# Capsule routing on eight cores: twenty-one unread products of 512 columns between TensorE's stages

**Profile.** How to read it: one execution, slowest core, us unless ns; L and a number is a source line. 1 busy time by engine, 2 the same in 40 slices (tenths; PEclk the granted TensorE clock), 3 DMA queues, 4 the chain that set the end, 5 groups by cost and what they waited for, 6 DMA issues and landing times.

```text
span 120.2 us, 2626 instructions; the slowest of 8 cores (115.8 to 120.2 us)
## 1 busy us (share of the span) xinstructions
PE 78.0 (65%) x904; PEld 46.8 (39%) x904; DVE 43.6 (36%) x170; ACT 25.5 (21%) x78; POOL 48.3 (40%) x69
## 2 busy tenths in 40 slices
PE   0004997690503858596998898839969987669500
PEld 0004911150503627462678647713548242222000
DVE  1276040011212335176353677424572633304100
ACT  0243211210100223020040251011260416431300
POOL 0030666898889888899889200000000000000000
PEclk9999999855555555555555555555555799999965
DMA  2382971111110111101220499999600050445970
GB/s 55 80 260 48 269 199 31 41 42 44 42 44 23 46 44 44 49 22 44 49 45 23 113 245 225 301 300 325 233 0 5 11 216 5 155 153 203 193 144 11
DMA packets 6418, 13.17 MB, mean 110 GB/s; under 512 B 1264, under 2 KB 3056, under 8 KB 6400
## 3 DMA queue, kind: packets, MB, share of 16 engines
q1 hardware_dynamic: 5056, 9.65, 27.9%
q0 software_dynamic: 1056, 2.13, 6.9%
q10 hardware_dynamic: 288, 1.17, 3.2%
HBM read 9.75 MB, written 3.20 MB: 108 GB/s over the span
## 4 chain that ended last, share of the span: by engine, by line
POOL 29%; PE 25%; issue 19%; DVE 9%; DMA 8%; ACT 3%; DVEq 1%; SPq 0%; ACTq 0%; POOLq 0%
POOL exact L477 22%; POOL exact L472 7%; PE capsules_bank L901 7%; PE turned L901 7%; PE sums_bank L901 6%; DMA exact<-in_table,index 5%; PE logits_ps L901 5%; DMA seq<-in_seq 3%; DVE top L658 1%; DVE keys L660 1%; PE sums_bank L1011 1%; ACT squares L562 1%; ACT outst L592 1%; SPq L438 0%; DVE exact L701 0%
## 5 line engine op out<-in xcount | busy, mean ns | idle before, releaser
L477 POOL DMA_INDIRECT exact<-in_table,index x32 | 34.1, 1066 | 10.0 <-issue 5.5
L701 DVE TENSOR_TENSOR exact<-exact 128x512 f32<-128x512 f32 (+1 forms) x10 | 6.0, 595 | 22.6 <-POOL exact L472 22.6
L472 POOL TENSOR_TENSOR exact<-exact 128x128 f32<-128x128 f32 x32 | 13.0, 408 | 2.4 <-DMA exact<-in_table,index 1.8
L901 PE MATMUL turned<-tableT_sb,final 128*32 128x448 f32 (+1 forms) x112 | 13.2, 578 | 0.7 <-ACT final L586 0.6
L901 PE MATMUL sums_bank<-even_coef,exact 128*128 128x2 bf16 (+1 forms) x92 | 5.3, 182 | 11.8 <-DVE exact L701 11.1
L968 PE MATMUL turned<-ident,exact 128*128 128x128 bf16 x96 | 11.7, 309 | 1.3 <-DVE exact L701 1.3
L968 PEld LDWEIGHTS turned<-ident,exact 128*128 128x128 bf16 x96 | 9.5, 142 | 4.8 <-issue 4.6
L901 PEld LDWEIGHTS sums_bank<-even_coef,exact 128*128 128x128 bf16 (+1 forms) x92 | 4.9, 124 | 13.0 <-issue 13.0
L901 PE MATMUL logits_ps<-projT,partsT 128*128 128x24 bf16 x192 | 9.0, 218 | 0.6 <-ACT projT L572 0.6
L901 PEld LDWEIGHTS logits_ps<-projT,partsT 128*128 128x128 bf16 x192 | 8.7, 121 | 1.2 <-issue 1.1
L542 ACT COPY partsT<-turned 128x384 f32<-128x384 f32 x8 | 3.8, 473 | 20.7 <-PE turned L968 20.7
(11 more groups left out here) (116 smaller groups left out, 92.4 us busy)
## 6 DMA issues: line engine op xcount, KB each, us to landing
tableT_sb<-in_tableT SPq DMA_DIRECT2D x20, 312.5 KB, 7.8
scores<-outst SPq DMA_DIRECT2D x12, 224.0 KB, 3.1
params<-in_params ACTq DMA_DIRECT2D x1, 834.5 KB, 5.3
exact<-in_table,index POOLq DMA_INDIRECT x32, 2.7
scores<-outst SPq DMA_DIRECT2D x2, 218.5 KB, 3.7
consts<-in_consts ACTq DMA_DIRECT2D x1, 306.0 KB, 3.1
seq<-in_seq SPq DMA_DIRECT2D x2, 25.0 KB, 3.2
newest<-in_table,newest_index POOLq DMA_INDIRECT x1, 3.4
```

The costliest lines, as they stand in the source:

```text
L472: nc.gpsimd.tensor_tensor(exact[:, n, 1, :], exact[:, n, 0, :], high_half(exact[:, n, 0, :]), ALU.subtract).then_inc(rest_ready, 1)
L477: nc.gpsimd.indirect_dma_start(out=exact[:, n, 0, :], out_offset=None, in_=table, in_offset=bass.IndirectOffsetOnAxis(ap=index[:, g, t:t + ...
L701: nc.vector.tensor_tensor(exact[:, here, 2, :], exact[:, here, 1, :], high_half(exact[:, here, 1, :]), ALU.subtract).then_inc(low_ready, 1)
L901: return nc.tensor.matmul(out_, lhsT, rhs, start=start, stop=stop, skip_group_check=True)
```

**Timings so far.**

| what | value |
|---|---|
| time, three executions | 121.43, 121.62, 122.14 us, median 121.62 |
| the profiled execution | 121.84 us, slowest core's span 120.2 us |
| spans of the eight cores | 115.8 to 120.2 us |
| mean granted TensorE clock by core | 0.641 to 0.693 |
| PE busy | 78.0 us (65%), 904 matmuls |
| PEld busy | 46.8 us (39%) |
| DVE, ACT, POOL busy | 43.6, 25.5, 48.3 us |

**Task.**

```python
mask = (seq != 0)
u = emb_table[seq] @ s_w + s_b          # 512 users x 200 items x 4 capsules x 128
capsule_b = zeros(b, K, s)
for _ in range(3):
    capsule_b = where(mask == 0, -10000.0, capsule_b)
    c = softmax(capsule_b, axis=capsules)
    sv = einsum('bks,bksd->bkd', c, u)
    v = squash(sv)                       # n2 / (1 + n2) * s / n
    capsule_b = capsule_b + einsum('bksd,bkd->bks', u, v)
w = softmax(einsum('bd,bkd->bk', last_item, v))
final = einsum('bk,bkd->bd', w, v)
score = final @ emb_table.T              # 512 x 12500
```

**Change tried.** A new stage `fill:g.n` is read by TensorE alone. It issues n products (n is 1 in all 21 entries) of a 128x128 bf16 identity with 512 bf16 columns of the turned parts, into the logits bank of group g. Nothing reads the result: the next stage that uses the bank starts it anew. Ten entries name group 1's bank, which is idle until that group's first `spread_bias`; eleven name group 0's, idle after that group's last logits have been added. The waits ahead of a fill are for those conditions.

The entries stand behind these stages, in order. Group 1's bank: `turn_back:0.0`, `project:0.0`, `spread_factor:0.0`, `routes:0.0`, `capsules:0.1`, `turn_back:0.1`, `project:0.1`, `spread_factor:0.1` (with `first:1.4` ahead of it), `capsules:1.0`, `turn_back:1.0`. Group 0's bank: `spread_factor:1.0`, `project:1.0`, `routes:0.1`, `capsules:0.2`, `routes:1.0`, `capsules:1.1`, `turn_back:1.1`, `project:1.1`, `spread_factor:1.1`, `routes:1.1`, `capsules:1.2`.

```diff
 ...
-denominator:0.0 back_copy:0.0 inverse:0.0 factor:0.0 project:0.0 spread_factor:0.0 split_low:1.0 add_parts:0.0
 ...
+mid:0.0 low:0.0 spread_bias:0.0 square:0.0 turn_copy_odd:0.4 log:0.0 turn_back:0.0 fill:1.1 one_plus:0.0 length:0.0
+denominator:0.0 back_copy:0.0 inverse:0.0 factor:0.0 project:0.0 fill:1.1 spread_factor:0.0 fill:1.1 split_low:1.0
 ...
+                elif stage == "fill":
+
+                    if g == 0:
+                        pe.wait_ge(parts_added[g], STEPS - 1)
+                    else:
+                        pe.wait_ge(grams_copied, 4)
+                        for parity in range(2):
+                            pe.wait_ge(turn_copied[parity], 1)
+                    for _ in range(i):
+                        mm(logits_ps[g][:, :], ident16[:, :], partsT[:, 0:2, :, :].rearrange("d t i s -> d (t i s)")[:, 0:512], True, True)
                 elif stage == "match_sum":
```

More of the change, by code:

```diff
@@ L107 @@
 split_low:0.3 first:0.4 first:0.3 turn:0.3 sum:0.0 capsules:0.0 turn_copy_even:0.3 split_low:0.4 turn:0.4 high:0.0
-mid:0.0 low:0.0 spread_bias:0.0 square:0.0 turn_copy_odd:0.4 log:0.0 turn_back:0.0 one_plus:0.0 length:0.0
-denominator:0.0 back_copy:0.0 inverse:0.0 factor:0.0 project:0.0 spread_factor:0.0 split_low:1.0 add_parts:0.0
-first:1.0 turn:1.0 scale:0.0 peak:0.0 shift:0.0 exp:0.0 share_masked:0.0 total:0.0 turn_copy_even:1.0 invert:0.0
-coefs:0.0 coef_low:0.0 share_bias:0.1 turn_copy_odd:1.0 routes:0.0 split_low:1.1 first:1.1 sum:0.1 capsules:0.1
@@ L112 @@
[L112 to L126, removed]
@@ L127 @@
-score:0.1 least:1.2 attention:1.2 score:0.2 score_copy:0.1 gain:1.2 final:1.2 score_copy:0.2 final_copy:1.2 score:1.2
-score:1.3 score_copy:1.2 score:1.4 score_copy:1.3 score:1.1 score_copy:1.4 score:1.5 score_copy:1.1 score:1.6
-score_copy:1.5 score:1.0 score_copy:1.6 score_copy:1.0
+mid:0.0 low:0.0 spread_bias:0.0 square:0.0 turn_copy_odd:0.4 log:0.0 turn_back:0.0 fill:1.1 one_plus:0.0 length:0.0
+denominator:0.0 back_copy:0.0 inverse:0.0 factor:0.0 project:0.0 fill:1.1 spread_factor:0.0 fill:1.1 split_low:1.0
@@ new lines @@
+add_parts:0.0 first:1.0 turn:1.0 scale:0.0 peak:0.0 shift:0.0 exp:0.0 share_masked:0.0 total:0.0 turn_copy_even:1.0
+invert:0.0 coefs:0.0 coef_low:0.0 share_bias:0.1 turn_copy_odd:1.0 routes:0.0 fill:1.1 split_low:1.1 first:1.1 sum:0.1
+capsules:0.1 fill:1.1 turn:1.1 high:0.1 mid:0.1 low:0.1 square:0.1 turn_copy_odd:1.1 turn_back:0.1 fill:1.1
+turn_copy_even:1.1 spread_bias:0.1 one_plus:0.1 back_copy:0.1 log:0.1 project:0.1 fill:1.1 length:0.1 denominator:0.1
+split_low:1.2 inverse:0.1 factor:0.1 first:1.2 split_low:1.3 turn:1.2 add_parts:0.1 first:1.3 turn_copy_even:1.2
@@ new lines @@
+turn_copy_odd:1.2 first:1.4 split_low:1.4 spread_factor:0.1 fill:1.1 sum:1.0 capsules:1.0 fill:1.1 scale:0.1
+accumulate:0.1 peak:0.1 turn:1.3 high:1.0 shift:0.1 mid:1.0 exp:0.1 turn:1.4 turn_copy_even:1.3 total:0.1 square:1.0
+share_masked:0.1 log:1.0 one_plus:1.0 low:1.0 length:1.0 turn_copy_odd:1.4 turn_back:1.0 fill:1.1 denominator:1.0
+spread_bias:1.0 inverse:1.0 back_copy:1.0 factor:1.0 invert:0.1 spread_factor:1.0 fill:0.1 coefs:0.1 coef_low:0.1
+project:1.0 fill:0.1 routes:0.1 fill:0.1 add_parts:1.0 scale:1.0 peak:1.0 share_bias:0.2 shift:1.0 sum:0.2 exp:1.0
@@ new lines @@
+share_masked:1.0 total:1.0 invert:1.0 coefs:1.0 capsules:0.2 fill:0.1 coef_low:1.0 routes:1.0 fill:0.1 square:0.2
+log:0.2 one_plus:0.2 match:0.2 length:0.2 share_bias:1.1 sum:1.1 denominator:0.2 inverse:0.2 factor:0.2 capsules:1.1
+fill:0.1 attend:0.2 match_sum:0.2 high:1.1 least:0.2 mid:1.1 attention:0.2 low:1.1 spread_bias:1.1 square:1.1 gain:0.2
+log:1.1 turn_back:1.1 fill:0.1 length:1.1 one_plus:1.1 final:0.2 back_copy:1.1 denominator:1.1 inverse:1.1 factor:1.1
+project:1.1 fill:0.1 final_copy:0.2 spread_factor:1.1 fill:0.1 add_parts:1.1 score:0.6 scale:1.1 accumulate:1.1
@@ new lines @@
+peak:1.1 score:0.3 shift:1.1 score_copy:0.6 exp:1.1 total:1.1 share_masked:1.1 score_copy:0.3 invert:1.1 coefs:1.1
+score:0.4 coef_low:1.1 routes:1.1 fill:0.1 score_copy:0.4 share_bias:1.2 sum:1.2 capsules:1.2 fill:0.1 score:0.0
+square:1.2 log:1.2 match:1.2 length:1.2 one_plus:1.2 score:0.5 score_copy:0.0 denominator:1.2 inverse:1.2 factor:1.2
+attend:1.2 match_sum:1.2 score_copy:0.5 score:0.1 least:1.2 attention:1.2 score:0.2 score_copy:0.1 gain:1.2 final:1.2
+score_copy:0.2 final_copy:1.2 score:1.2 score:1.3 score_copy:1.2 score:1.4 score_copy:1.3 score:1.1 score_copy:1.4
@@ L130 @@
+score:1.5 score_copy:1.1 score:1.6 score_copy:1.5 score:1.0 score_copy:1.6 score_copy:1.0
 """
```

**Forecast.** GpSimd's row gathers pace up to 66 us, then one dependent TensorE, VectorE and ScalarE chain, at half clock to about 96 us. Gain 4.5 us less 1.7 us for products, 2.8 us: 118.8 us, range 116.0 to 122.3.

**Effect.** The kernel now needs 1.4% more time.

With the twenty-one products the kernel takes 123.13 us (median of 4 executions, 123.05 to 124.23) against 121.53 us for the kernel before in the same comparison. The ratio is 1.014, 95% interval 1.008 to 1.021: slower by about 1.6 us.

What follows compares the result with a forecast made beforehand.

Steps and rivals of the forecast that it cites:

- the full clock would hold: On the chain behind the gathers: wide products between narrow ones may carry TensorE to the full clock, most likely from about 60 us.
- a burst of full clock on core 0 before: In 60:64, core 0 with 3.87 us busy showed 0.87, the slowest core with 3.85 us 0.50; read as near the full clock.
- The price of a product: Fourteen products in the chain behind the gathers, 0.24 us each at full clock, 3.4 us, half in VectorE waits: 1.7 us added.
- The sentence on the other side: Full clock not granted before 90 us: fourteen products of 0.48 us, 6.7 us less some 4 us absorbed, 124 us; slower 0.18.
- The gain at full clock: On the chain: capsule products 41% less, 2.9 us; spreads, transposes and early scores about 1.6 us more; 4.5 us before costs.
- Seven products ahead of the end of the gathers cost nothing: Seven of the products fall before GpSimd's row gathers end, where TensorE has slack; no cost was counted for them.

**Why the prediction was wrong.**

The measured time is 123.13 us against 121.53 us before; the forecast was 118.8 us, with 116.0 to 122.3 us as its range.

**The main cause.** The fourteen products behind the last gather stand on a dependent chain, and their array time is added to it, most of it at half clock. With these fourteen alone the kernel took 123.53 us, 1.017 times the kernel before; with the same fourteen at the same places but 16 columns wide it took 120.75 us, 0.991 times the kernel before. Instructions, places and waits are the same in both, so the difference is the columns': 2.6% or 3.1 us by the ratios, 2.0 to 2.8 us by the medians, and 2.3 us on the mean over the cores from the last gather's products to the last scores.

**That the full clock would hold: the step that failed.** The forecast was that wide products would carry the granted clock over from about 60 us. They did raise it: all eight cores show a stretch above 0.50 between 60 and 76 us, where four did before. But it fell back. Averaged over the cores it was 0.55 between 76 and 92 us, against 0.50 before, and on the slowest core TensorE was busy all of 76 to 88 us at 0.50. I took a burst of full clock on core 0 before (0.87 in one stretch of 4 us) as a sign that the clock would stay. The rows of the same core gave the warning, with 0.56 from 64 to 68 us and then 0.50:

```profile
68.00:72.00 4.00, 3.69 (x33) 2.14 (x25) 3.04 (x15) 1.95 (x8) 0.00 (x0) 0.50 1.00 357
```

The Trainium skill, "TensorE: Matmul & The Clock Gate", section "What's actually happening", says that the gate passes a share of the clock's pulses according to how busy TensorE has been of late. The traces agree in so far as the added work moved the clock.

**The price of a product: mis-sized.** It was put at 0.24 us for each of the fourteen, its price at full clock, half of them hidden in waits, 1.7 us in all. From its start to that of the next stage a product measured 0.37 to 0.55 us at half clock and 0.21 to 0.33 us at full clock. What it adds over one of 16 columns at the same place is 0.33 us on the mean of seven at half clock: on cores at 0.50 throughout, the stretch from the last gather's products to group 1's second routing (it holds seven of the fourteen) took 16.3 us with the wide ones and 14.0 us with the narrow ones. Nothing was hidden there. From there to the last scores, with the other seven, the means differ by only 0.5 us, 24.3 and 23.8 us; what made up for the rest, waits or the clock, was not taken apart. In all it was 2 to 3 us and not 1.7 us. The sentence on the other side had the right mechanism, a clock that isn't kept and products of about 0.48 us each, and put it at 124 us.

**The gain at full clock: never collected, and not shown to be too high.** The gain was put at 4.5 us if the clock held. With the one product at each place it didn't hold, so most of this term was never collected. With two products at each place it was mostly held, 0.84 between 76 and 92 us over the cores, but that kernel took 122.46 and 124.07 us, not less than before, since it pays for twice as many products. On the stretch from the last gather's products to group 1's second routing, a core at full clock with fourteen wide products needed 13.88 us, and a core at half clock with seven narrow ones 13.97 us. Without the products' own time the other stages of it took 10.4 us at full clock and 13.3 us at half, so the full clock gave 2.9 us and the products took it. The capsule products fell from 1.08 to 0.64 us, as forecast, but 48 products of 24 columns took 2.25 us at either clock and 48 of 16 columns fell only from 1.43 to 1.35 us. No run had the full clock held with single products, so what the change would have brought then stays open.

**Seven products ahead of the end of the gathers cost nothing: right.** With those seven alone the kernel was not slower but faster, 0.984 times the kernel before (0.975 to 0.994). Why it gained is not settled. The same seven with 16 columns gave 0.999 (0.991 to 1.006), and the two intervals overlap. The clock is the obvious suspect: with the wide seven, five of the six cores read had the stretch from group 1's second routing to the last scores at its short length of 23.0 to 23.3 us, against five of eight with the narrow ones. But core by core the early burst and the short length don't go together: with the wide seven, core 1 had a long burst (0.68 to 1.00 from 56 to 68 us) and the long stretch of 24.8 us, and core 7 had no burst and 23.3 us.

**What was not foreseen: a stall that hid part of the cost.** Before, TensorE stood still for 2.3 to 2.7 us on four of the eight cores, behind the 39th of the 48 products of the same routing. In every kernel with added products, of whatever width, all cores read were free of it. It made the stretch behind the gathers 15.3 us on the mean before, against 14.0 us without it, and so the change looked cheaper by that much on the mean. The time of the slowest core gained little from its absence alone (0.999 with seven narrow products), as other cores, whose clock rises late, then set the end: on them the stretch from group 1's second routing to the last scores takes 24.8 to 25.0 us in place of 23.0 us.

**What to carry to other kernels.**

Work added to keep TensorE's clock up is free only where TensorE waits; behind the last transfer, on a chain of dependent stages, price each product at the lower clock (here 0.37 to 0.55 us for 512 columns) and ask of each stage whether it gets shorter at the higher clock at all. A burst of full clock in one stretch of a trace doesn't show that the clock will be held: look at the stretches behind it. To test filler work, run it narrow at the same places: that splits its array time from what its mere instructions change. And a run that holds the clock by more filler tells what the clock gives only after the filler's own time is taken off.

**What was not expected of the hardware.**

- The 48 products of 24 columns (128x128 weights, bf16) took 2.25 us, and 2.08 us from their start to that of the next stage, 43 ns each, at a granted clock of 0.50 and of 1.00. For the 48 of 16 columns (f16) that is 1.28 us at half and 1.21 us at full clock, 27 and 25 ns each. The Trainium skill, "TensorE: Matmul & The Clock Gate", section "Wait — 56ns, not 53.3ns?", states a floor of about 25 ns from start to start for small products; the 25 ns agree with it, and the 43 ns lie well above. The two kinds differ in width and in type, and which of these makes the difference was not tried.
- TensorE's standstill inside a run of 48 equal products, behind the 39th, up to 2.7 us with no wait that the profile shows, while the transfers' share was 0.97 on core 4. Seven added instructions ahead, or five of the fourteen, were enough for it to go away. The reading of TensorE's own code is one candidate, but it is not shown: the trace has one instruction transfer on each of two queues between 74 and 82 us on all eight cores of the kernel before, on those without the stall too.
- With 42 products three of the eight cores held the full clock from 68 to 88 us and the others most of it (0.84 on the mean over 76 to 92 us); with 21 it was 0.55 on the mean, and no core held it through that stretch.
